# Slot-by-token one-hots built by comparison, the normalised store on another queue, and a reordered entry

**Profiler page.** One profiled execution on the slowest core, in us unless ns is written; L12 is line 12 of the kernel. 1 busy time (PEld: TensorE's weight loads), 2 busy tenths in 40 slices (PEclk: granted clock), 3 DMA queues, 4 the chain that ended last, 5 costly groups with the idle time before them and its releaser, 6 DMA issues.

```text
span 390.5 us, 6230 instructions
## 1 busy us (share of the span) xinstructions
PE 319.4 (82%) x2260; PEld 216.6 (55%) x2260; DVE 250.5 (64%) x571; ACT 193.9 (50%) x355; POOL 132.0 (34%) x150
## 2 busy tenths in 40 slices
PE   0678777817879879799736999999989899999995
PEld 0447434305757667677611345554567677777763
DVE  0456799502563463444658877866388889988876
ACT  1135332102243044044322477778679788888882
POOL 4248259074223303570630442011010534443200
PEclk9989668555898899899975599999999999999998
DMA  3861564336654453560042330003000021000001
GB/s 104 217 189 62 95 87 55 55 35 35 128 121 44 126 124 40 119 170 2 0 94 57 76 79 2 4 3 111 1 0 2 20 89 55 2 1 0 3 0 55
DMA packets 12348, 24.00 MB, mean 61 GB/s; under 512 B 1988, under 2 KB 7004, under 8 KB 11997
## 3 DMA queue, kind: packets, MB, share of 16 engines
q1 hardware_dynamic: 11293, 21.50, 22.0%
q0 software_dynamic: 1024, 2.10, 6.9%
HBM read 20.88 MB, written 2.62 MB: 60 GB/s over the span
## 4 chain that ended last, share of the span: by engine, by line
PE 58%; DMA 15%; DVE 14%; ACT 6%; issue 3%; POOL 3%; SPq 0%; DVEq 0%; POOLq 0%; ACTq 0%
PE bank L757 50%; DMA normalised<-xn 8%; DMA x<-in_x 3%; PE bank L956 3%; DMA xg<-normalised,slot_token 2%; DVE score L1600 2%; DVE pbuf L1403 2%; DVE xn L1275 2%; DMA big<-q_parts 1%; PE bank L906 1%; ACT splits L646 1%; PE bank L968 1%; POOL rstd L452 1%; DVE st L1262 1%; POOL big L514 1%
## 5 line engine op out<-in xcount | busy, mean ns | idle before, releaser
L757 PE MATMUL bank<-frbuf,splits 128*128 128x512 f32 x384 | 95.7, 399 | 1.3 <-DVE frbuf L1646 0.9
L757 PEld LDWEIGHTS bank<-frbuf,splits 128*128 128x128 f32 x384 | 69.8, 188 | 21.2 <-issue 5.3
L1646 DVE TENSOR_TENSOR frbuf<-pbuf,frbuf 128x512 fp32r<-128x512 f32 x64 | 52.3, 826 | 11.9 <-ACT pbuf L751 11.4
L504 POOL DMA_INDIRECT xg<-normalised,slot_token x32 | 30.6, 955 | 65.2 <-DVE slot_token L1423 47.8
L1600 DVE TENSOR_REDUCE score<-bank 128x2 f32<-128x512 f32 x64 | 42.0, 687 | 14.5 <-PE bank L757 13.8
L747 ACT ACTIVATE frbuf<-bank,biases 128x512 fp32r<-128x512 f32 x64 | 44.2, 691 | 13.1 <-PE bank L757 9.7
L723 ACT ACTIVATE pbuf<-bank 128x512 f32<-128x512 f32 x64 | 37.1, 598 | 15.6 <-PE bank L757 15.3
L1429 DVE CAST splits<-bank 128x1024 fp32r<-128x1024 bf16 x16 | 19.6, 1225 | 39.1 <-PE bank L757 27.7
L751 ACT ACTIVATE pbuf<-bank,biases 128x512 f32<-128x512 f32 x64 | 43.7, 683 | 0.0
L757 PE MATMUL bank<-splits,frbuf 128*128 128x512 f32 (+1 forms) x144 | 38.2, 424 | 0.8 <-ACT frbuf L668 0.8
L640 ACT COPY ctxT<-bank 128x512 f32<-128x512 f32 x8 | 4.7, 586 | 67.6 <-PE bank L906 50.1
(11 more groups left out here) (197 smaller groups left out, 512.1 us busy)
## 6 DMA issues: line engine op xcount, KB each, us to landing
big<-in_w SPq DMA_DIRECT2D x8, 704.0 KB
ew<-in_ew SPq DMA_DIRECT2D x16, 256.0 KB, 3.3
big<-in_w SPq DMA_DIRECT2D x8, 352.0 KB
ks<-k_parts SPq DMA_DIRECT2D x8, 256.0 KB
big<-q_parts SPq DMA_DIRECT2D x8, 192.0 KB
k_parts<-parts SPq DMA_DIRECT2D x1, 768.0 KB, 3.9
x<-in_x SPq DMA_DIRECT2D x1, 512.0 KB, 13.1
normalised<-xn SPq DMA_DIRECT2D x2, 256.0 KB, 18.3
```

The lines of the kernel that those rows point to most:

```text
L504: pool.indirect_dma_start(out=xg[:, g % 2, j, :], out_offset=None, in_=xn_dram, in_offset=bass.IndirectOffsetOnAxis(ap=slot_token[:, g % 3 ...
L757: return pe.matmul(out_, lhsT, rhs, start=start, stop=stop, skip_group_check=True)
L1646: v.tensor_tensor(out=actl[:, n % NA, :], in0=act[:, n % 4, :], in1=acth[:, n % NA, :].bitcast(F32), op=ALU.subtract).then_inc(f_lo, 1)
```

**Timings so far.**

| what | before |
|---|---|
| time, median of 3 runs | 389.87 us |
| profiled execution, its span | 390.5 us |
| TensorE (PE) busy | 319.4 us (82%) |
| VectorE (DVE) busy | 250.5 us (64%) |
| ScalarE (ACT) busy | 193.9 us (50%) |
| GpSimd (POOL) busy | 132.0 us (34%) |
| chain that ended last, by engine | PE 58%; DMA 15%; DVE 14%; ACT 6% |
| of that, DMA of the normalised rows to DRAM | 8% |

**Task.**

```python
x = x + _L0_xattn_ref(_layernorm(x, axis=-1), ctx_768, ...)
x = x + _L0_ffn_ref(_layernorm(x, axis=-1), ...)
x = x + _L1_xattn_ref(_layernorm(x, axis=-1), ctx_768, ...)
x = x + _L1_ffn_ref(_layernorm(x, axis=-1), ...)

def _L0_ffn_ref(x, gate_w, gate_b, w1, w2, w3, ws1, ws2, ws3):
    E = 64
    K = 6
    CAP = 64
    scores = jax.nn.softmax(xf @ gate_w.T, axis=-1)
    _, idx = jax.lax.top_k(scores + gate_b, K)
    weights = jnp.take_along_axis(scores, idx, axis=1) * ROUTE_SCALE
    ...
    xb = jnp.zeros((E, CAP, D), xf.dtype).at[se, pos].set(xf[tok], mode='drop')
    h = jax.nn.silu(jnp.einsum('ecd,eid->eci', xb, w1)) * jnp.einsum('ecd,eid->eci', xb, w3)
    yb = jnp.einsum('eci,edi->ecd', h, w2)
    ...
    y = jnp.zeros_like(xf).at[tok].add(contrib * wf[:, None])
    z = jax.nn.silu(xf @ ws1.T) * (xf @ ws3.T) @ ws2.T
    return (y + z).reshape(shape)
```

**Modification.**

- Entry: x is loaded in two halves, first in the SyncE queue; the context and its weights are loaded from ScalarE's queue, the 97th row of the weights by itself.
- The normalised rows go to DRAM from ScalarE's queue. The loads of the stacked keys of the third part (`keys_stacked`) are spread over the ring's refills for groups 3 to 6.
- The six chosen experts of a token come from `match_replace` and one comparison, in place of `max_index` and five operations.
- Slot-by-token one-hots are made by comparing a row of token numbers (`iota_t`, a new tile that GpSimd fills once) with the token of each slot: VectorE three of the four blocks (`tensor_scalar`, is_equal), ScalarE the fourth by two activations, relu(1 - |token - t|). They have two buffers now. TensorE's transposes of one-hots and the copies are gone; the token-by-slot one-hots have two buffers in place of three.
- The products of the shared experts move from GpSimd to VectorE and their output matmuls into group 0; the transposes of a group move to other PSUM banks; the next `dispatch` stands ahead of the second half of the output split.

```diff
         ew = sb("ew", [P, RING1, 2, F1])
-        onehots = [pbuf[:, 0, :], pbuf[:, 1, :],
-                   ew[:, :, :, :].rearrange("p r i f -> p (r i f)")[:, 0:2048].bitcast(BF16)]
+        onehots = [pbuf[:, 0, :], pbuf[:, 1, :]]
+        silu_sh = ew[0:I0, 0:2, :, :]
+        iota_t = ew[:, 2, :, :].rearrange("p i f -> p (i f)")
...
         xb = ctxT[:, :].rearrange("p (a s) -> p a s", a=2)
-        PTs = splits
+        PTs = [splits[:, :, :], frbuf[:, 1024:1024 + NPAIR * T].rearrange("p (j t) -> p j t", j=NPAIR)]
         wslot = sb("wslot", [P, 3, NPAIR])
         slot_token = sb("slot_token", [P, 3, NPAIR], U32)
-        token_f = sb("token_f", [P, NPAIR])
+        token_f = sb("token_f", [P, 3, NPAIR])
         token_i = sb("token_i", [P, NC, 2], I32)
...
                              ew2_in[:, e, :, :]).then_inc(ld_w1[e], 16)
-            sp.dma_start(ctxT[0:CD, :], ctx_in).then_inc(ld_ctx, 16)
-            sp.dma_start(packc[:, :, :], packc_in).then_inc(ld_packc, 16)
-            sp.dma_start(x[:, :, :], x_in.rearrange("(c p) d -> p c d", p=P)).then_inc(ld_x, 16)
+            for h2 in range(2):
+                sp.dma_start(x[:, 4 * h2:4 * h2 + 4, :],
+                             x_in.rearrange("(c p) d -> p c d", p=P)[:, 4 * h2:4 * h2 + 4, :]
+                             ).then_inc(ld_x[h2], 16)
             sp.dma_start(packa[:, :], packa_in).then_inc(ld_packa, 16)
...
             sp.dma_start(kscratch.rearrange("j p t -> p j t"), parts[:, :, :]).then_inc(kd_out, 16)
             sp.wait_ge(kd_out, 16)
-            for i, part in enumerate(PARTS_K):
+
+            def keys_stacked(i):
                 sp.dma_start(ks[i * HD:(i + 1) * HD, :, :],
-                             kscratch[part].rearrange("(d h) t -> d h t", d=HD)).then_inc(ks_in, 16)
-
-            for h2 in range(2):
-                sp.wait_ge(ln_out, 3 + h2)
-                sp.dma_start(xn_dram.rearrange("(c p) d -> p c d", p=P)[:, 4 * h2:4 * h2 + 4, :],
-                             xn[:, 4 * h2:4 * h2 + 4, :]).then_inc(xn_out, 16)
+                             kscratch[PARTS_K[i]].rearrange("(d h) t -> d h t", d=HD)
+                             ).then_inc(ks_in, 16)
+
             for g in range(RING0, NG):
                 sp.wait_ge(e_Y, g - RING0 + 1)
                 group_weights(g)
-
-            sp.wait_ge(e_T, NPAIR * (NG - NG % 3))
-            for e in range(RING1):
+                if g < RING0 + NCOMB // 2:
+                    keys_stacked(2 * (g - RING0))
+                    keys_stacked(2 * (g - RING0) + 1)
+
+            sp.wait_ge(sh_sb, 4)
+            for e in range(2):
                 expert_weights(e)
...
             pool.iota(token_i[:, :, 0], pattern=[[P, NC]], base=0, channel_multiplier=0)
             chained(pool.iota(token_i[:, :, 1], pattern=[[0, NC]], base=0, channel_multiplier=1))
+            row_i = xg[:, :, :, :].rearrange("p a j d -> p (a j d)").bitcast(I32)
+            chained(pool.iota(row_i, pattern=[[1, T]], base=0, channel_multiplier=0))
+            pool.tensor_copy(iota_t, row_i).then_inc(c_iota, 1)
+            pool.wait_ge(c_iota, 1)
             chained(pool.tensor_copy(sparts[:, :, :, 3:5],
...
                 pool.tensor_tensor(out=sparts[:, cs, :, 2], in0=sres[:, cs, :],
                                    in1=sparts[:, cs, :, 1], op=ALU.subtract).then_inc(g_parts, 1)
             pool.wait_ge(g_parts, 2)
-
-            for i in range(4):
-                part = hs[i // 2][:, half(i % 2)]
-                pool.wait_ge(sh_sil, i + 1)
-                pool.tensor_tensor(out=part, in0=part, in1=shared_silu(i),
-                                   op=ALU.mult).then_inc(sh_sb, 1)
-            pool.wait_ge(sh_sb, 4)
             pool.wait_ge(xn_out, 32)
...
         @block.scalar
         def _(a):
+            a.dma_start(ctxT[0:CD, :], ctx_in).then_inc(ld_ctx, 16)
+            a.dma_start(packc[0:CD, :, :], packc_in[0:CD]).then_inc(ld_packc, 16)
+            a.dma_start(packc[CD:CD + 1, :, :], packc_in[CD:CD + 1]).then_inc(ld_packc, 16)
+
+            def normalised_rows(h2):
+                a.wait_ge(ln_out, 3 + h2)
+                a.dma_start(xn_dram.rearrange("(c p) d -> p c d", p=P)[:, 4 * h2:4 * h2 + 4, :],
+                            xn[:, 4 * h2:4 * h2 + 4, :]).then_inc(xn_out, 16)
             for h2 in range(2):
                 a.wait_ge(k0_ps, h2 + 1)
...
-                a.copy(xb[:, g % 2, :], bank[7][:, :]).then_inc(e_xb, 1)
-
-            def dispatch_odd(g, j):
-                a.wait_ge(e_T, NPAIR * g + j + 1)
-                if g >= 1:
-                    a.wait_ge(e_comb, g)
-                a.copy(PTs[:, j, :], bank[4][:, :].bitcast(BF16)).then_inc(e_PTa, 1)
-
-            dispatch_odd(0, 1)
+                a.copy(xb[:, g % 2, :], bank[3][:, :]).then_inc(e_xb, 1)
+
+            def last_onehot(g):
+
+                a.wait_ge(e_id, g + 1)
+                if g >= 2:
+                    a.wait_ge(e_comb, g - 1)
+                a.activation(xnT[:, :], iota_t, ACT.Abs, bias=token_f[:, g % 3, 3:4], scale=-1.0
+                             ).then_inc(a_step, 1)
+                a.wait_ge(a_step, g + 1)
+                a.activation(PTs[g % 2][:, 3, :], xnT[:, :], ACT.Relu, bias=1.0, scale=-1.0
+                             ).then_inc(e_PTa, 1)
+
             gathered(0)
+            a.wait_ge(c_iota, 1)
+            last_onehot(0)
             for g in range(NG):
                 for p2 in range(2):
                     a.wait_ge(e_H, 2 * g + p2 + 1)
                                  bank[5 + p2][:, 0:2 * SI].rearrange(
                                      "p (j i) -> p j i", j=2)[:, :, 0:I0],
                                  ACT.Silu).then_inc(e_sil, 1)
+                a.wait_ge(e_gTp, g + 1)
+                a.copy(gT[:, :, :], bank[4][0:I0, :].rearrange(
+                    "p (j s) -> p j s", j=NPAIR)).then_inc(e_gT, 1)
                 if g + 1 < NG:
                     gathered(g + 1)
-                if g >= 1:
-                    dispatch_odd(g, 1)
-                a.wait_ge(e_gTp, g + 1)
-                a.copy(gT[:, :, :], bank[7][0:I0, :].rearrange(
-                    "p (j s) -> p j s", j=NPAIR)).then_inc(e_gT, 1)
-                dispatch_odd(g, 3)
+                    last_onehot(g + 1)
                 a.wait_ge(e_Y, g + 1)
                 a.copy(yh, bank[7][:, :].rearrange("p (j d) -> p j d", j=NPAIR)).then_inc(e_yh, 1)
...
+                return onehots[g % 2][:, c * GS + j * P:c * GS + (j + 1) * P]
             def gathered_transposes(g):
                 pe.wait_ge(e_xg[g], 16 * NPAIR)
-                if g >= 2:
-                    pe.wait_ge(e_yl, g - 1)
+                if g >= 1:
+                    pe.wait_ge(e_xb, g)
                 for j in range(NPAIR):
-                    ins = pe.transpose(bank[7][:, chunk(j)], xg[:, g % 2, j, :], ident[:, :])
+                    ins = pe.transpose(bank[3][:, chunk(j)], xg[:, g % 2, j, :], ident[:, :])
                 ins.then_inc(e_xgT, 1)
             def combine(g, b=None):
-                pe.wait_ge(e_PTa, 2 * (g + 1))
-                pe.wait_ge(e_PTv, 2 * (g + 1))
+                pe.wait_ge(e_PTv, g + 1)
+                pe.wait_ge(e_PTa, g + 1)
                 for i in range(2) if b is None else [b % 2]:
                     for y, ready in ((yh, e_yh), (yl, e_yl)):
                         pe.wait_ge(ready, g + 1)
                         for j in range(NPAIR):
                             if b is None:
-                                out_, slots = bank[i][:, :], two_batches(PTs[:, j, :], i)
+                                out_, slots = bank[i][:, :], two_batches(PTs[g % 2][:, j, :], i)
                             else:
                                 out_ = bank[i][:, b // 2 * TB:(b // 2 + 1) * TB]
-                                slots = PTs[:, j, batch(b)]
+                                slots = PTs[g % 2][:, j, batch(b)]
                             ins = mm(out_, y[:, j, :], slots, start=False,
                                      stop=(g == NG - 1 and j == NPAIR - 1 and y is yl))
...
                     if j % 2:
                         ins.then_inc(e_H, 1)
-            def dispatch_transposes(g, j):
-                if 2 * g + j // 2:
-
-                    pe.wait_ge((e_PTv, e_PTa)[j % 2], 2 * g + j // 2)
-                for c in range(NC):
-                    ins = pe.transpose(bank[3 + j % 2][:, :].bitcast(BF16)[:, chunk(c)],
-                                       onehot(g, c, j), identb[:, :])
-                ins.then_inc(e_T, 1)
-
             def hidden_transposes(g):
                 pe.wait_ge(e_gv, g + 1)
-
-                if g + 1 < NG:
-                    pe.wait_ge(e_xb, g + 2)
-                else:
-                    pe.wait_ge(e_yl, g)
                 for j in range(NPAIR):
-                    ins = pe.transpose(bank[7][0:I0, chunk(j)], gv[:, j, :], ident[:, :])
```

(154 more changed lines are left out.)

**After the run.** The changed kernel takes 361.94 us (median of 4 executions, 355.46 to 367.09), before 389.86 us in the same comparison. The profiled execution took 359.17 us, with a span of 357.1 us against 390.5 before: 33.4 us less.

What follows compares the result with a forecast made beforehand. The store of the normalised rows held the first half and TensorE set the loop's period; after the change ScalarE would limit at 9.4 us a group. Gains of 17 + 18 + 1 = 36 us gave 354 us, range 347 to 363.

Steps and rivals of the forecast that it cites:

- 17 us up to the first combine: First half: earlier store, tokens and gathers, less what the shared outputs take back, gain 17 us to the first combine.
- 18 us in six periods of the group loop: Group loop: each of six periods gets 3 us shorter, 18 us in all.
- 1 us behind: Behind the six periods: 1 us gained; the attention and the last layer stay as they are.
- The wait and the low clock should go, and the transposes go.: Group loop: TensorE's 1.86 us wait, the 0.50 clock and 32 transposes a group go; 8.3 us of TensorE work stay.
- ScalarE then limits, 9.4 us a group.: Group loop: gT, the gather's copy and two 1.01 us activations stand before yh on ScalarE, so 9.4 us a group.
- the way to a slower kernel, near 393 us: Group loop: key loads starve weights and gathers and compares hold VectorE, over 6 us more a group; slower 0.01.
- The store of the normalised rows, issued from ScalarE with the keys behind the ring's weights, is ready before the tokens.: First half: the store, landing at 77.8 us behind the keys in SyncE's queue, would be ready long before the tokens.
- x first and in halves, I estimate 4 us less.: Entry: x, at 13.12 us before, is loaded first and in halves, bringing the tokens an estimated 4 us earlier.
- The shorter choice of six experts and the faster one-hots give about 4 more.: Before the first gathers: shorter expert choice and faster one-hots bring the tokens about 4 us earlier, by estimate.
- The shared outputs in group 0 take little back.: Group 0: shared outputs, now inside it, take back little of the earlier gathers, leaving 17 us to the first combine.
- 61 us: First half: gathers begin near 61 us instead of 78.6 us.

**Why the prediction came out as it did.**

The prediction was 354 us, range 347 to 363, from 17 us up to the first combine, 18 us in six periods of the group loop and 1 us behind. The measured median is 361.94 us. The two profiled executions give 20.7, 11.3 and 1.3 us; the changed kernel's took 359.17 us.

**The main cause of the gain** is that VectorE now makes the next token-by-slot one-hots ahead of the output split, so that TensorE no longer waits for them and then begins its combine at half clock. Two kernels show it; both are the changed one with the key loads issued early, ahead of the group loop. With the statement in its new place the kernel took 364.8 us; with that one statement put back behind the split it took 390.75 us. That is as slow as the kernel before (389.4 us beside it), though it has the new entry, the compared one-hots and the shorter choice. From the combine of group 0 to that of group 6 these two took 54.9 and 79.9 us. With the statement put back TensorE waited 3.73 us a group, its granted clock was 0.50 behind the wait, and a combine took 5.5 us, not 3.9.

The parts do not add up to the whole. By the points of time, the changed kernel gains only 11.3 of its 33.4 us of span in the six periods (63.6 us, before 74.9), and 20.7 ahead of them: 8.6 up to the first routing matmul, 5.5 to the first tokens, 9.3 more because the store no longer holds the gathers, less 2.7 in group 0. But without the statement most of that is lost again: the kernel with it put back started its first combine 6.2 us earlier than the kernel before and needed about 5 us more for the six periods.

In the old code the statement could not stand as early: the one-hots of group g + 3 took the buffer whose last transposes TensorE makes at the end of group g (this is read from the code). The trace of the kernel before shows how much earlier it could have stood:

```profile
111.07 1.23 DVE L1429 CAST splits<-bank 128x1024 fp32r<-128x1024 bf16 x1 [1.67 <-PE bank L956]
...
113.98 2.28 DVE L1403 TENSOR_TENSOR pbuf<-rk,iota_s 128x4096 bf16<-128x4096 bf16 x1
```

The transposes end at 111.22 us and VectorE's copy at 112.30, so the one-hots could have begun about 1.7 us earlier, by my estimate, against a wait of 1.86 us. The kernel before with this statement alone moved was not run. How much of the loop's gain needs the compared one-hots stays open.

**"The wait and the low clock should go, and the transposes go."** Right where no gather was late. But the step counted the wait and the clock at 3 us a group together with the transposes; the statement's place alone was worth 25.0 us in the six periods, 4.2 each, once the transposes were gone. Dropping TensorE's transposes without moving the statement gained nothing in the loop: 13.5 us a group against 13.9 in the middle groups, and 79.9 us for the six periods against 74.9.

**"ScalarE then limits, 9.4 us a group."** This is the step that failed: the saving was put at 18 us and was 11.3. The changed kernel needs 10.6 us a group (63.6 for six). Its longest waits are not for ScalarE but for the gathered rows: 9.9 us over four groups, and the stretch after the longest wait ran at clock 0.50. With the key loads taken out of the ring a group took 9.2 us. So 9.4 was a fair size for the work of the engines, though no sum of rows gave it, and the missed term is the DMA: eight loads of 256 KB were moved into exactly the groups whose gathers are on the path. The last gather of one group landed 12.1 us after its issue (median before: 3.6). The prediction had this only as the way to a slower kernel, near 393 us; 6 us a group over six periods gives 390, and both are within 1% of the kernel before.

**"The store of the normalised rows, issued from ScalarE with the keys behind the ring's weights, is ready before the tokens."** Right in effect, wrong in half its reason. With the store on ScalarE's queue but the keys early, the gathers still began at 69.9 us; with the store on SyncE's queue and the keys in the ring they began at 55.3. The move of the keys freed the store, its queue did nothing. The Trainium skill, page "DMA: Bandwidth & Descriptors", section "Issuing engines are not separate DMA queues", says that transfers started by different engines run on the same 16 DMA engines. The runs agree: beside early keys the gathers began at 69.9 us with the store on ScalarE's queue and at 68.2 us with it on SyncE's.

The key loads cost something wherever they stood: 14.7 us of delay to the gathers' start when issued ahead of the loop (69.9 against 55.2), 9.9 us of gather waits in the ring, 17.7 us at the last group's gathers when issued behind the ring's last refill. The three kernels took 364.8, 361.9 and 366.1 us. While the keys loaded, the profile shows a DMA share of 0.44 at 54 GB/s: a slow transfer that occupies much. Each load writes 8 partitions. The Trainium skill, same page, section "Why a DMA increments its semaphore by 16 and not by 1", says that a transfer is spread over the largest number of DMA engines up to 16 that divides the slowest dimension of both sides, and that from SyncE or ScalarE these are the lowest-numbered ones; 8 of 16 agrees with the share of 0.44, but no run here tells the DMA engines apart.

**"x first and in halves, I estimate 4 us less."** Mis-sized: with the old entry put back in the kernel with early keys, the first tokens came 7.2 us later and the median rose from 364.8 to 372.0 us; between the changed kernel and the one before, the routing matmuls start 8.6 us earlier. Not x alone was late but the context's weights: TensorE's first matmul waited for them until 13.2 us, and until 7.6 us after:

```profile
13.21 3.75 PE L757 MATMUL bank<-ctxT,packc 97*128 97x512 f32 x4 [13.21 <-DMA packc<-in_packc]
```

```profile
7.58 3.75 PE L772 MATMUL bank<-ctxT,packc 97*128 97x512 f32 x4 [7.58 <-DMA packc<-in_packc]
```

The Trainium skill, in the same page and section, gives a rule by which their 97 rows in one transfer would use one DMA engine, since 97 is prime, and 96 rows use 16. The two landing times agree with it, though order and queue were changed with them.

**"The shorter choice of six experts and the faster one-hots give about 4 more."** They gave 5.5 us: from the first routing matmul to the tokens of the first slots 24.0 us before and 18.5 after.

**"The shared outputs in group 0 take little back."** They and the rest of group 0 took 2.7 us of 23.4. In this execution TensorE's clock stayed at 0.50 from 65 to 80 us, behind the wait for the first gathered rows; in the trace of the kernel with only the store back on SyncE's queue it was up from 70 us on, and the first combine started at 79.6 and not 83.5 us. What decides between the two is not shown. The first gather started 5.8 us earlier than predicted (55.2 and not 61 us), and this hid a good part of the miss in the loop. The range held because two errors of opposite sign met: 3.7 us more up to the first combine, 6.7 us less in the loop. That is luck.

**What to carry to other kernels.**

A wait of a busy engine costs more than its length when the clock falls behind it: look at the granted clock in the stretch after the wait and count both. Work taken off TensorE is gained only if the wait in its gap goes as well; otherwise the gap grows, here from 1.86 to 3.73 us, of which 0.6 us is a block of transposes that stood there and the rest new work of ScalarE ahead of the copy that VectorE waits for. A slow transfer, here 54 GB/s at a DMA share of 0.44, is not free beside a gather or a store on the path, in whatever queue: count its occupied time against each place it could stand, and check what gathers or stores run beside it.

**What the runs showed of the hardware.**

- GpSimd's descriptor work is held while VectorE runs its large one-hot operation. The first indirect DMA of a group took 2.75 us when it began beside the 2.29 us compare (changed kernel), and 0.94 us in the kernel where that compare stood behind the output split (99.17 us in the next group of lines). It delays a group's gathers by 1.8 us; no run here isolates what that costs in time. The Trainium skill, page "SBUF — State Buffer", section "SBUF: two separate sides", describes it as an exclusive lock of the port pair that the two engines share. From the timeline of the changed kernel:

```profile
105.78 2.29 DVE L1393 TENSOR_TENSOR pbuf<-rk,iota_s 128x4096 bf16<-128x4096 bf16 x1
106.14 2.75 POOL L507 DMA_INDIRECT xg<-normalised,slot_token  x1 [4.85 <-DVE slot_token L1413]
```

- The same in the other direction, from the timeline of the kernel with the statement put back behind the split. The three compares that take 2.07 us by themselves took 10.46 us beside GpSimd's memsets:

```profile
99.17 0.94 POOL L507 DMA_INDIRECT xg<-normalised,slot_token  x1 [10.54 <-DVE slot_token L1413]
...
157.38 10.46 DVE L1421 TENSOR_SCALAR splits<-ew,token_f 128x1024 fp32r<-128x1024 f32 x3 [4.73 <-PE bank L772]
157.65 7.35 POOL L512 MEMSET ks<- 3x8192 int32 x1
165.06 2.23 POOL L517 MEMSET big<- 64x2048 f32 x1
```

- ScalarE's one-hot costs 1.15 and 1.06 us for its two activations of 1,024 columns; VectorE's costs 0.69 us.
